# Start-up loads, set-up work and engine orders of a four-layer graph kernel rearranged

## What was changed

Loads: the weights of q, k and v each get their own semaphore and are issued right after the first graph's transposed input; the adjacency matrix, Wo and the other biases come next, then the first graph's x, then the group b. The group c (layer 3) is issued after the first graph's stacking of k. Set-up: the transposed adjacency, the attention's bias, the masks and the degrees are no longer made ahead of the loops but after the first k and v steps. The conversions of the weights of layer 3 go two graphs later, their foldings (`fold_u3`, `fold_u5`) one graph later. The table has new places for nearly all steps; the hundreds differ for the scores of head 0 (PE), the norm of layer 0 and several steps of c and d on DVE and ScalarE.

```diff
 TABLE (PE, DVE, ScalarE, GpSimd, SyncE), some of its lines
-        ("x", 0, None, None, 3, 0, 3),
-        ("q", 0, 26, 3, 25, None, 0),
-        ("k", 0, 40, 13, 36, None, 1),
-        ("v", 0, 45, None, 41, None, None),
-        ("scores", 0, 100, 27, 101, None, None),
+        ("x", 0, None, None, 11, 1, 0),
+        ("q", 0, 30, 11, 26, None, 2),
+        ("k", 0, 41, 21, 37, None, 3),
+        ("v", 0, 43, None, 41, None, None),
+        ("scores", 0, 55, 31, 100, None, None),
...
-        ("turn", 7, 137, None, 133, None, None),
-        ("mix", 1, 143, None, None, None, None),
-        ("out", 0, 213, 147, 207, 203, None),
-        ("norm", 0, None, 159, None, None, None),
+        ("turn", 7, 138, None, 134, None, None),
+        ("mix", 1, 142, None, None, None, None),
+        ("out", 0, 211, 154, 146, 205, None),
+        ("norm", 0, None, 237, None, None, None),
...  c, scores of head 2
-        ("scores", 2, 442, 419, 446, None, None),
+        ("scores", 2, 439, 423, 443, None, None),
...  d
-        ("mix", 0, 541, 517, 539, None, None),
+        ("mix", 0, 537, 517, 533, None, None),
...
-            loads_a = [(adj_i, rows(adj)), (w_raw[0], rows(Wq)), (bqc[:], bq),
-                       (w_raw[1], rows(Wk)), (bkc[:], bk), (w_raw[2], rows(Wv)),
-                       (wo[:], rows(Wo)), (bvc[:], bv), (bor, wide(bo))]
+            loads_a = [(adj_i, rows(adj)), (wo[:], rows(Wo)), (bvc[:], bv), (bor, wide(bo))]
...
-            sp.dma_start(a_xT[:], graph_rows(xT, 0)).then_inc(xT_loaded.sem, 16)
-            sp.dma_start(a_x[:], graph_rows(x, 0)).then_inc(x_loaded.sem, 16)
-            for sig, loads in ((a_loaded, loads_a), (b_loaded, loads_b), (c_loaded, loads_c)):
+            def load(sig, loads):
                 for dst, src in loads:
                     sp.dma_start(dst, src).then_inc(sig.sem, 16)
+            load(xT_loaded, [(a_xT[:], graph_rows(xT, 0))])
+            load(wq_loaded, [(w_raw[0], rows(Wq)), (bqc[:], bq)])
+            load(wk_loaded, [(w_raw[1], rows(Wk)), (bkc[:], bk)])
+            load(wv_loaded, [(w_raw[2], rows(Wv))])
+            load(a_loaded, loads_a)
+            load(x_loaded, [(a_x[:], graph_rows(x, 0))])
+            load(b_loaded, loads_b)
...
+            def stack_first(stack_keys):
+                def step(g, k):
+                    stack_keys(g, k)
+                    if isinstance(g, int) and g == 0:
+                        load(c_loaded, loads_c)
+                return step
...  TensorE
             pe.wait_ge(ident_set.sem, 1)
-            pe.wait_ge(adjf_set.sem, 1)
-            turn(bk_at, adj_f).then_inc(adjT_in.sem, 1)
-            pe.wait_ge(bvw_set.sem, 1)
-            for k in range(DC):
-                last = pe.matmul(bk_as[:, 0, :], bv_wide[:, k, :], wo[:, k, :], start=(k == 0), stop=(k == DC - 1))
-            last.then_inc(ab_in.sem, 1)
-            pe.wait_ge(a_loaded.sem, LOADED["a"])
-            pe.wait_ge(adjT_set.sem, 1)
-            pe.wait_ge(ab_set.sem, 1)
-            pe.wait_ge(w_low_set.sem, 3)
             pe.wait_ge(consts_set.sem, 2)
+            def adj_turn():
+                pe.wait_ge(adjf_set.sem, 1)
+                turn(bk_b, adj_f).then_inc(adjT_in.sem, 1)
+                pe.wait_ge(bvw_set.sem, 1)
+                pe.wait_ge(a_loaded.sem, LOADED["a"])
+                for k in range(DC):
+                    last = pe.matmul(bk_cm[:, 0, :], bv_wide[:, k, :], wo[:, k, :], start=(k == 0), stop=(k == DC - 1))
+                last.then_inc(ab_in.sem, 1)
...
-                ("a", "q"): aq, ("a", "k"): ak, ("a", "v"): av, ("a", "scores"): a_scores,
+                ("a", "q"): once(aq, (w_low_set, 1)), ("a", "k"): once(ak, (w_low_set, 2)), ("a", "v"): av_first, ("a", "scores"): a_scores,
...  VectorE
-                ("a", "q"): aq, ("a", "k"): after(ak, fold_b), ("a", "scores"): a_scores_first, ("a", "normalise"): a_normalise,
+                ("a", "q"): aq, ("a", "k"): after(ak, masks, fold_b), ("a", "scores"): a_scores_first, ("a", "normalise"): a_normalise,
...  GpSimd
-            pool.wait_ge(ab_set.sem, 1)
```

More of the change, by code:

```diff
@@ L84 @@
-        ("norm", 0, None, 159, None, None, None),
+        ("x", 0, None, None, 11, 1, 0),
[3 more added lines that the diff above has]
+        ("scores", 0, 55, 31, 100, None, None),
+        ("scores", 1, 101, 33, 103, None, None),
+        ("normalise", 0, None, 34, None, 14, None),
+        ("scores", 2, 103, 38, 106, None, None),
+        ("normalise", 1, None, 40, None, 15, None),
+        ("turn", 0, 106, None, 105, None, None),
@@ new lines @@
+        ("scores", 3, 108, 42, 109, None, None),
+        ("normalise", 2, None, 45, None, 17, None),
+        ("turn", 1, 110, None, 110, None, None),
+        ("scores", 4, 113, 49, 114, None, None),
+        ("normalise", 3, None, 47, None, 19, None),
+        ("turn", 2, 114, None, 113, None, None),
+        ("scores", 5, 116, 51, 116, None, None),
+        ("normalise", 4, None, 52, None, 22, None),
+        ("turn", 3, 117, None, 115, None, None),
+        ("scores", 6, 119, 59, 122, None, None),
@@ new lines @@
+        ("normalise", 5, None, 100, None, 102, None),
+        ("turn", 4, 124, None, 124, None, None),
+        ("mix", 0, 120, None, None, 116, 201),
+        ("scores", 7, 123, 102, 127, None, None),
+        ("normalise", 6, None, 108, None, 104, None),
+        ("turn", 5, 131, None, 128, None, None),
+        ("normalise", 7, None, 112, None, 106, None),
+        ("turn", 6, 136, None, 131, None, None),
+        ("turn", 7, 138, None, 134, None, None),
+        ("mix", 1, 142, None, None, None, None),
@@ L85 @@
+        ("out", 0, 211, 154, 146, 205, None),
+        ("norm", 0, None, 237, None, None, None),
     ],
     "b": [
[L87 to L91, removed]
-        ("x2", 0, None, None, None, None, None),
-        ("f", 0, None, 316, 342, 311, None),
-        ("scores", 0, 348, 321, 348, None, None),
@@ L95 @@
[L95 to L98, removed]
+        ("x", 0, 309, 246, 308, 221, None),
+        ("z", 0, 315, 257, 317, None, None),
+        ("z", 1, 322, 303, 320, None, None),
+        ("near", 0, 335, 315, None, 307, None),
+        ("norm1", 0, None, 319, None, None, None),
+        ("x2", 0, None, None, None, None, None),
+        ("f", 0, None, 322, 340, 310, None),
@@ L99 @@
+        ("scores", 0, 348, 326, 347, None, None),
+        ("turn", 0, 353, 330, 349, None, None),
+        ("mix", 0, 400, None, 401, None, None),
+        ("out", 0, 404, 341, None, 318, None),
+        ("norm2", 0, None, 356, None, None, None),
     ],
     "c": [
[L101 to L110, removed]
-        ("scores", 2, 442, 419, 446, None, None),
[L112 to L124, removed]
+        ("x", 0, 421, 401, 418, None, None),
+        ("f", 0, 425, 404, 421, None, None),
@@ new lines @@
+        ("f1", 0, 428, 406, None, 403, None),
+        ("wh", 0, 427, 407, 423, None, None),
+        ("wh", 1, 432, 414, 430, None, None),
+        ("wh", 2, 440, 418, 435, None, None),
+        ("wh", 3, 446, 425, 442, None, None),
+        ("scores", 0, 429, 409, 432, None, None),
+        ("scores", 1, 434, 413, 436, None, None),
+        ("normalise", 0, None, 416, None, 408, None),
+        ("scores", 2, 439, 423, 443, None, None),
+        ("normalise", 1, None, 420, None, 409, None),
+        ("turn", 0, 444, 424, 438, None, None),
@@ new lines @@
+        ("scores", 3, 450, 428, 450, None, None),
+        ("normalise", 2, None, 427, None, 412, None),
+        ("turn", 1, 449, 429, 445, None, None),
+        ("mix", 0, 451, 432, 448, None, None),
+        ("normalise", 3, None, 435, None, 413, None),
+        ("turn", 2, 454, 436, 451, None, None),
+        ("mix", 1, 502, 439, 502, None, None),
+        ("turn", 3, 505, 443, 504, None, None),
+        ("mix", 2, 507, 444, 507, None, None),
+        ("mix", 3, 512, 450, 512, None, None),
@@ L125 @@
+        ("join", 0, 518, 458, 519, 500, None),
     ],
     "d": [
-        ("scores", 0, 525, 457, 530, None, None),
-        ("turn", 0, 536, 507, 534, None, None),
-        ("mix", 0, 541, 517, 539, None, None),
[L130 to L134, removed]
+        ("scores", 0, 526, 505, 525, None, None),
@@ L135 @@
+        ("turn", 0, 533, 510, 529, None, None),
+        ("mix", 0, 537, 517, 533, None, None),
+        ("x", 0, 545, None, 539, 511, None),
+        ("ffn1", 0, 547, None, 544, None, None),
+        ("ffn2", 0, 552, 548, None, 520, None),
+        ("norm3", 0, None, 553, None, 523, None),
+        ("norm4", 0, None, 555, None, None, 504),
     ],
@@ L284, in build @@
         a_loaded, b_loaded, c_loaded = signal("a_loaded"), signal("b_loaded"), signal("c_loaded")
+        wq_loaded, wk_loaded, wv_loaded = signal("wq_loaded"), signal("wk_loaded"), signal("wv_loaded")
         ident_set, consts_set = signal("ident_set"), signal("consts_set")
@@ L422, in _ @@
                 ("a", "q"): stack(a_qs, (a_qh, a_ql, a_qh), ql_set, q_stacked),
```

(74 more changed lines are left out.)

## What the kernel has to compute

```python
x = _layernorm(x + _L0_gnn_ref(x, adj, Wq, bq, Wk, bk, Wv, bv, Wo, bo))   # masked attention, 8 heads
x = _layernorm(x + _L1_gnn_ref(x, adj, W, b))        # deg*(x@Wi.T + b) + adj @ (x@Wj.T)
x = _layernorm(x + _L2_gnn_ref(x, adj, W, a_src, a_dst))      # one graph-attention head
x = _layernorm(x + _L3_gnn_ref(x, adj, W_heads, a_heads, W_out, a_out,
                               w1, b1, w2, b2, gamma, beta))  # 4 heads, a joining head, feed-forward
```

```python
q, k, v = (split_heads(h @ W.T + b) for W, b in ((Wq, bq), (Wk, bk), (Wv, bv)))
scores = where(adj == 0, -inf, q @ k.T / sqrt(32))
out = merge_heads(softmax(scores) @ v) @ Wo.T + bo
```

## The kernel as it stood

| | before |
|---|---|
| median of 3 runs | 1822.84 us (1821.69 to 1826.25) |
| the profiled execution, its span | 1828.29 us, 1826.5 us |
| mean granted TensorE clock | 0.966 |
| busy PE / PEld / DVE / ACT / POOL | 1691.4 / 1476.7 / 1489.5 / 1220.4 / 933.4 us |
| share of PE in the chain that ended last | 86% |

### One profiled run, no edit

The page is one execution under the profiler, slowest core; times in us unless marked ns, Lnnn a source line. Parts: engine busy times, 40 slices in busy tenths (PEclk is TensorE's granted clock), DMA queues, the critical chain, the costliest instruction groups (busy, mean ns, idle before and its releaser), DMA issues.

```text
span 1826.5 us, 39142 instructions
## 1 busy us (share of the span) xinstructions
PE 1691.4 (93%) x11024; PEld 1476.7 (81%) x11024; DVE 1489.5 (82%) x5056; ACT 1220.4 (67%) x3372; POOL 933.4 (51%) x1647
## 2 busy tenths in 40 slices
PE   2667999999999999999999999999999999998875
PEld 2455888888888888888888889888888888876664
DVE  4435799888888898988888889898888888988763
ACT  2435687777777777777777777777777777854441
POOL 2233555556555555555655555655555555553321
PEclk8668999999999999999999999999999999999996
DMA  6111112221111212222111121222111111100000
GB/s 204 41 47 47 48 47 52 52 52 39 39 41 41 52 46 52 52 52 52 34 40 40 46 52 46 52 52 52 41 40 42 39 50 47 45 13 7 7 6 12
DMA packets 69736, 82.97 MB, mean 45 GB/s; under 512 B 14784, under 2 KB 44864, under 8 KB 69568
## 3 DMA queue, kind: packets, MB, share of 16 engines
q1 hardware_dynamic: 69696, 82.51, 17.6%
HBM read 23.73 MB, written 8.39 MB: 18 GB/s over the span
## 4 chain that ended last, share of the span: by engine, by line
PE 86%; DVE 7%; ACT 2%; issue 2%; SPq 2%; DMA 1%; POOL 0%; DVEq 0%; POOLq 0%; ACTq 0%
PE bk_cm L453 10%; PE bk_cm L532 9%; PE bk_d L444 8%; PE bk_at L437 7%; PE bk_d L633 6%; PE bk_b L444 6%; PE bk_cm L633 6%; PE bk_as L453 5%; PE bk_b L532 5%; PE bk_as L495 4%; PE bk_ao L513 3%; PE bk_ao L444 3%; PE bk_ct L437 3%; PE bk_at L453 3%; PE bk_b L437 1%
## 5 line engine op out<-in xcount | busy, mean ns | idle before, releaser
L1237 POOL TENSOR_SCALAR a_p<-a_p,a_inv 128x256 f32<-128x256 f32 x512 | 258.6, 519 | 293.4 <-DVE a_inv L1002 293.4
L736 ACT ACTIVATE a_p<-a_s,a_max 128x256 f32<-128x256 f32 x512 | 254.7, 502 | 34.0 <-DVE a_max L988 34.0
L988 DVE CUSTOM_DVE_ANT_0 a_s<-bk_as,neg 128x256 f32<-128x256 f32 x512 | 195.6, 419 | 93.7 <-PE bk_as L495 89.3
L1237 POOL TENSOR_SCALAR c_p<-c_p,c_inv 128x256 f32<-128x256 f32 x256 | 144.5, 577 | 243.4 <-DVE c_inv L1108 243.0
L708 ACT ACTIVATE a_pT<-bk_at 128x512 f32<-128x512 f32 x256 | 151.8, 593 | 65.2 <-PE bk_at L437 62.5
L495 PE MATMUL bk_as<-a_ks,a_qs 96*128 96x256 f32 x512 | 133.4, 344 | 47.0 <-DMA a_ks<-a_kl 30.2
L437 PE MATMUL bk_at<-ident,a_p 128*128 128x128 f32 x1024 | 165.0, 285 | 11.0 <-ACT a_pT L708 6.6
L453 PE MATMUL bk_cm<-c_pT_h,wh_h 128*128 128x256 f32 x512 | 159.5, 311 | 10.0 <-DVE c_hT L1117 8.2
L750 ACT ACTIVATE c_p<-c_s,c_nm 128x256 f32<-128x256 f32 x320 | 160.0, 506 | 12.9 <-DVE c_s L1056 7.7
L437 PEld LDWEIGHTS bk_at<-ident,a_p 128*128 128x128 f32 x1024 | 120.2, 144 | 43.2 <-issue 14.4
L1200 POOL TENSOR_TENSOR norm_ve<-norm_mv,eps 128x2 f32<-128x2 f32 x160 | 31.7, 198 | 228.9 <-DVE norm_mv L956 228.9
(11 more groups left out here) (205 smaller groups left out, 5544.5 us busy)
## 6 DMA issues: line engine op xcount, KB each, us to landing
a_qs<-a_qh SPq DMA_DIRECT2D x256, 64.0 KB, 2.0
a_ks<-a_kh SPq DMA_DIRECT2D x256, 64.0 KB, 2.0
a_xT<-in_xT_dram SPq DMA_DIRECT2D x32, 256.0 KB, 2.9
a_x<-in_x_dram SPq DMA_DIRECT2D x32, 256.0 KB, 2.8
a_qs<-a_ql SPq DMA_DIRECT2D x128, 64.0 KB, 2.0
a_ks<-a_kl SPq DMA_DIRECT2D x128, 64.0 KB, 2.0
out_dram<-c_out SPq DMA_DIRECT2D x32, 256.0 KB, 2.2
c_hT<-in_a_dram SPq DMA_DIRECT2D x1, 1024.0 KB, 9.1
```

The source lines that it names most:

```text
L736: last = act.activation(a_p[:, h % 2, m, :], a_s[:, h % 2, m, :], ACT.Exp, bias=a_max[:, h % 2, m:m + 1], scale=-1.0, accum_out=a_sum[:, h ...
L988: last = dve.tensor_tensor_reduce(a_s[:, h % 2, m, :], bk_as[:, m, :], neg[:, m, :], -SCALE, HUGE, ALU.add, ALU.min, a_max[:, h % 2, m:m + 1])
L1237: last = pool.tensor_scalar(p[:, m, :], p[:, m, :], inv[:, m:m + 1], 1.0, ALU.mult, ALU.mult)
```

## Timing with the edit

New time over old: 0.9961, so close to no change.

| | before | after |
|---|---|---|
| median | 1824.05 us (7 runs, 1821.69 to 1826.25) | 1817.33 us (7 runs, 1814.47 to 1819.88) |
| ratio, 95% interval | | 0.9961 (0.9950 to 0.9972) |
| the profiled execution, its span | 1828.29 us, 1826.5 us | 1818.05 us, 1816.3 us |
| mean granted clock | 0.966 | 0.964 |
| busy PE / DVE / POOL | 1691.4 / 1489.5 / 933.4 us | 1691.8 / 1466.0 / 975.6 us |

The change takes 6.7 us off; by the interval it is 5 to 9 us.

A forecast was written before the change was run, and what follows sets the result against it. The prediction took TensorE to bound the kernel, never waiting in the long middle, so the gain lay at the start. Its sum was 1822.8 - 9 (start) + 1 (small stalls), near 1815 us, between 1804 and 1831.

The forecast's parts named there:

- The start: Before the first scores: q product near 8.5 us, 9.8 us sooner, scores from 39.81 to about 30.5; 9 us off.
- The filling iterations: Iterations after the start: expected to follow one another as before, with no term of their own in the sum.
- The middle: Long middle, TensorE busy 690.00 of 690.00 us: no order of steps can shorten it, a new one only brings stalls.
- small stalls: In the middle: 1 us allowed in total, as the new order uses up the slack before the scores.
- The slack between the last stacking DMA of k and its scores: In the middle: some 2 us, used up as two TensorE steps of nearly 2 us leave from between.
- The way to a slower kernel: Head 0's scores wait 0.6 us or more for stacking each iteration: 16 us over 27, about 1830 us; slower 0.21.
- The drain: Last of the kernel's three parts, after the middle: named, but given no change and no term in the sum.

## Afterwards

### Why the prediction was right about the time and wrong about where it came from

The forecast was 1815 us; the kernel took 1817.33 us, 6.7 us (5 to 9) less than before. The main cause of the gain is the earlier start (the first q product comes 10.8 us sooner), and it counts only because the next graph's input is now loaded ahead of group c's loads: the new start with the old order of the engines took 1829.91 us against 1822.08, with SyncE's own order made new as well 1820.75 against 1824.66, ratio 0.9975 (0.9964 to 0.9986). The new orders of the other engines bring it to the 0.9961 (0.9950 to 0.9972) of the full change; the two intervals overlap. By themselves, without the new start, the new orders took 1825.45 us against 1822.08.

- **The start was sized at 9 us, with the first q product near 8.5 us and the first scores near 30.5.** They came at 7.56 and 28.96 us, 10.8 us early. The loads were there by 4.9 us, not 5.3 (the last of them was the bias of q, which shares the semaphore of Wq), and the low part of x took 1.28 us, not 1.65. The mechanism was right, the size a little low.
- **The filling iterations were expected to follow one another as before. This step failed.** They gave back 6.6 us. Nothing had been priced for the set-up work that the change moves out of the start: the low parts of layer 3's weights went from 29 us, where TensorE stood waiting for the first stacking, to 122 us, where with the old engine orders they held a transposition up for 3.70 us. In that iteration TensorE waited 5.4 us for GpSimd's normalisations against 0.4 before. The foldings went one graph later, which alone put the kernel before 3.0 us back in its trace (timed 1.0012, 0.9999 to 1.0025). The new table alone put it back by 2.3 us at the same point. These three overlap and were not added up to the 6.6 us. With the new start and the old orders of all engines but SyncE 6.1 us of lead go, and between the two kernels without the foldings 6.3 us, so neither the new orders alone nor the foldings alone are the reason. No run moved the low parts alone, so their share is read from the waits and not tested by itself.
- **The middle was said to have no gain in it, and 1 us was allowed for small stalls.** This held. TensorE was busy for 689.90 of 690.00 us, and the change lost 1.3 us over 26 iterations (50.96 to 51.01 us each). The kernel before with the new table alone lost 1.3 us over the same graphs, and so did the changed kernel without the foldings (1.2 us); four kernels with the old orders lay between 0.1 us more and 1.3 us less than the kernel before. So the loss goes with the table, and its size is no better known than by that spread. Nearly all of it is busy time of TensorE (1324.7 to 1326.0 us); which steps pay for it stays open.
- **The slack between the last stacking DMA of k and its scores was said to be used up.** It was: some 2 us before, 0.3 us after. The way to a slower kernel, a wait of 0.6 us or more there in each iteration, did not come about; no wait of TensorE is listed between 200 and 1600 us.
- **The drain was left out of the sum. This is the second miss.** From the first layer-1 product of graph 29 to the last store the kernel before took 229.8 us and the changed one 222.4; TensorE was idle for 48.5 us of it before and for 41.1 us after. In four other kernels with the old order of TensorE's steps it was idle there for 48.5 to 48.7 us, in two others with the new order for 41.1 and 41.3 us. So the new orders take some 7.5 us of waiting out of the drain in every trace. The length of the drain varies more (225.5 to 226.9 us in those four, 217.3 and 216.8 in those two), because TensorE's busy time in it varies from 175.7 to 181.3 us with the granted clock, see the last section.

The sum as it came out in the traces is -10.8 + 6.6 + 1.3 - 7.3 = -10.2 us. The profiled execution of the kernel before had the longest drain of the five kernels with the old order. With the median of the five, 226.82 us, less 222.36, I estimate the drain's term at -4.5 and the sum at -10.8 + 6.6 + 1.3 - 4.5 = -7.4 us, near the 6.7 us between the medians. The forecast had -9 + 1: two terms that were left out, one of each sign, nearly cancelled. That the time came within 2.3 us of the forecast is luck to that extent.

The rows below are VectorE's in the changed kernel, in time order, while the foldings (L924) meet the work of GpSimd:

```profile
112.44 0.42 DVE L924 CUSTOM_DVE_ANT_0 c_pT<-w,c_p 128x256 f32<-128x256 f32 x1
...
121.39 1.19 DVE L924 CUSTOM_DVE_ANT_0 c_pT<-w,c_p 128x256 f32<-128x256 f32 x1
...
122.62 1.37 DVE L924 CUSTOM_DVE_ANT_0 c_pT<-w,c_p 128x256 f32<-128x256 f32 x1
...
124.61 0.79 DVE L924 CUSTOM_DVE_ANT_0 c_pT<-w,c_p 128x256 f32<-128x256 f32 x1
...
125.44 1.36 DVE L924 CUSTOM_DVE_ANT_0 c_pT<-w,c_p 128x256 f32<-128x256 f32 x1
...
126.81 0.67 DVE L1033 TENSOR_TENSOR a_res<-bk_ao,a_res 128x512 f32<-128x512 f32 x1
```

and GpSimd's in the same stretch:

```profile
121.00 1.30 POOL L1300 TENSOR_TENSOR b_res<-x,deg_bias 128x512 f32<-128x512 f32 x1
122.26 2.86 POOL L1251 TENSOR_TENSOR w_l<-c_s,w_h 128x512 fp32r<-128x512 f32 x2
125.08 2.85 POOL L1251 TENSOR_TENSOR w_l<-c_p,w_h 128x512 fp32r<-128x512 f32 x2
```

The same reduction takes 0.42 us while GpSimd rests and 0.79 to 1.37 us beside its work. A subtraction of GpSimd (half of a row x2) takes 1.43 us here and 1.24 us in the kernel before, where VectorE ran other set-up work beside it and no folding. The residual sum at 126.81 comes behind them, and TensorE's mix waited 2.29 us for it at 127.53 us. So these two pieces of work, moved to the same stretch, each took longer than in their other places. This agrees with the Trainium skill, SBUF — State Buffer, section "SBUF: two separate sides": VectorE and GpSimd share a pair of ports, and an operation of VectorE with two SBUF inputs and one of GpSimd that reads SBUF exclude each other for a whole instruction.

### What to carry to other kernels

Set-up work that ran while the critical engine waited for its first data cost nothing here; before moving such work later, look at what stands behind it there in the order of the engine that does it, and price it. In a queue that works in order, a group of loads moved later must go behind the next iteration's input, or that input pays for it: here it cost 12 us. A change of an engine's order shows in the fill, the middle and the drain with different signs, so each wants its own term: by the same step of the same graph in both traces, and by the idle time of the critical engine, which does not depend on where a step stands in the iteration.

### What the runs showed that was not expected

- Issuing a DMA by SyncE took 0.43 to 0.59 us in most cases, but now and then much more in a run of many loads: 3.17 us for the 24th load before, 2.74 us for a load of 1 KB (bf1c) with the new start and the old order, 3.57 us for a load of 256 KB (wf) in the changed kernel. The change moves such a stall and does not remove it.
- In the drain TensorE has gaps, and its clock is not always granted in full there. The same stretch, from the first layer-1 product of graph 29 to the joining product of graph 31, in the kernel before:

```profile
1594.20:1784.90 190.70, 158.06 (x895) 131.47 (x893) 141.23 (x414) 96.39 (x245) 72.22 (x131) 0.98 0.03 8
```

in the changed kernel:

```profile
1591.40:1776.10 184.70, 159.63 (x897) 134.18 (x895) 138.97 (x420) 95.90 (x245) 77.24 (x134) 0.96 0.03 8
```

and in the kernel before with the new table alone:

```profile
1597.90:1777.90 180.00, 154.71 (x896) 130.52 (x894) 139.12 (x420) 95.59 (x245) 77.52 (x134) 0.99 0.03 8
```

and in the kernel before without the foldings:

```profile
1584.90:1772.70 187.80, 155.21 (x896) 129.13 (x894) 141.19 (x414) 96.37 (x245) 72.00 (x131) 1.00 0.03 8
```

(columns as in the busy time by stretch above; the granted clock is the number third from the end.) The length less TensorE's busy time is its idle time: 32.6 us in both kernels with the old orders (190.70 - 158.06 and 187.80 - 155.21), 25.1 and 25.3 us with the new ones. It hardly varies. The busy time does, for the same 895 to 897 matmuls: 154.71 and 155.21 us at a mean clock of 0.99 and 1.00, 158.06 us at 0.98, 159.63 us at 0.96. The part of the changed kernel's trace from 1726 to 1742 us has a mean granted clock of 0.68, so a part of it ran at the lower of the two levels, 2.4 and 1.2 GHz; TensorE was busy for 11.87 of those 16 us. A fall of the clock in the drain thus goes with 3 to 5 us.
- The clock also goes with the single times. The executions of the kernel before with the new table alone ran from 1819.50 us at a mean clock of 0.968 to 1827.38 us at 0.962, and those of the kernel before beside them from 1819.60 us at 0.972 to 1824.28 us at 0.966. In the trace the new table alone is ahead by its shorter waits in the drain, in the median it is not, and its median execution has a mean clock of 0.964 against 0.969. So the clock seems to take back what the drain gives; why it is granted less often there was not tested.
